# Post-norm transformer layer on one core: residual loaded in 16 tiles, and a new order of work between attention and feed-forward

**Trace summary.** How to read it: one execution, slowest core, us unless ns; L and a number is a source line. 1 busy time by engine, 2 the same in 40 slices (tenths; PEclk the granted TensorE clock), 3 DMA queues, 4 the chain that set the end, 5 groups by cost and what they waited for, 6 DMA issues and landing times.

```text
span 1076.3 us, 15066 instructions
## 1 busy us (share of the span) xinstructions
PE 1047.0 (97%) x5014; PEld 884.8 (82%) x5014; DVE 759.4 (71%) x2109; ACT 476.2 (44%) x1114; POOL 369.0 (34%) x264
## 2 busy tenths in 40 slices
PE   8999999899999999999999999979999999999997
PEld 7887888788888888888888888768887888788885
DVE  6676767688888888888888898745465355455656
ACT  6465555456555555555555465522422222222220
POOL 4254234334343434244335354431152033123101
PEclk9999999999999999999999999989999999999999
DMA  7887676756666665765574455401021011011022
GB/s 254 258 282 229 197 232 174 227 181 187 195 192 187 176 200 182 198 199 168 156 209 149 145 159 152 137 20 40 1 79 40 1 59 41 19 39 40 10 79 79
DMA packets 95614, 149.90 MB, mean 139 GB/s; under 512 B 9008, under 2 KB 60208, under 8 KB 95536
## 3 DMA queue, kind: packets, MB, share of 16 engines
q1 hardware_dynamic: 88624, 136.35, 41.9%
q10 hardware_dynamic: 6912, 12.59, 4.0%
HBM read 94.37 MB, written 54.53 MB: 138 GB/s over the span
## 4 chain that ended last, share of the span: by engine, by line
PE 84%; DVE 6%; DMA 5%; ACT 2%; issue 2%; POOL 1%; SPq 1%; POOLq 0%; DVEq 0%
PE ps L1236 63%; PE ps L1454 10%; PE ps L1272 10%; DMA aside<-turned 2%; DMA v_aside<-stage 1%; PE ps L1374 1%; ACT probs L798 1%; DVE stats L931 1%; DMA vals<-v_aside 1%; DVE turned L1038 1%; DVE probs L1060 1%; DMA probs<-in_w_v 1%; DVE probs L1027 1%; DVE qt_lo L884 0%; POOL raw L611 0%
## 5 line engine op out<-in xcount | busy, mean ns | idle before, releaser
L585 POOL TENSOR_TENSOR pt_lo<-pt_lo,pt_hi 128x512 fp32r<-128x512 f32 (+1 forms) x128 | 200.1, 1585 | 295.9 <-ACT pt_hi L741 295.0
L798 ACT ACTIVATE probs<-probs,negmax 128x128 f32<-128x128 f32 (+3 forms) x256 | 141.0, 552 | 170.1 <-DVE negmax L1065 170.1
L611 POOL TENSOR_SCALAR raw<-fraw,nthr 128x512 f32<-128x512 f32 x48 | 85.1, 1778 | 196.0 <-DVE wk_hi L964 80.0
L1236 PE MATMUL ps<-xt_hi,wa_hi 128*128 128x512 f32 x384 | 149.8, 390 | 0.8 <-DVE wa_lo L964 0.8
L1236 PE MATMUL ps<-xt_hi,wa_lo 128*128 128x512 f32 x384 | 150.2, 391 | 0.0
L1236 PE MATMUL ps<-xt_lo,wa_hi 128*128 128x512 f32 x384 | 150.0, 391 | 0.0
L1038 DVE STREAM_TRANSPOSE turned<-probs 128x256 f32<-128x256 f32 (+1 forms) x384 | 137.2, 383 | 13.1 <-DMA aside<-turned 10.8
L1272 PE MATMUL ps<-pt_hi,vals 128*128 128x512 f32 (+3 forms) x512 | 124.1, 315 | 2.7 <-DMA vals<-v_aside 2.7
L1236 PE MATMUL ps<-wd_hi,mid_hi 128*128 128x512 f32 x256 | 102.2, 399 | 5.7 <-DVE resid_late L912 5.7
L1060 DVE CUSTOM_DVE_ANT_0 probs<-ps,mask 128x256 f32<-128x256 f32 (+2 forms) x192 | 102.8, 551 | 2.7 <-PE ps L1236 0.9
L781 ACT ACTIVATE probs<-ps,scales 128x512 f32<-128x512 f32 x64 | 44.1, 689 | 135.8 <-PE ps L1236 135.7
(11 more groups left out here) (141 smaller groups left out, 2171.0 us busy)
## 6 DMA issues: line engine op xcount, KB each, us to landing
aside<-turned SPq DMA_DIRECT2D x64, 640.0 KB, 3.0
pt_lo<-aside SPq DMA_DIRECT2D x256, 160.0 KB, 3.2
v_aside<-stage SPq DMA_DIRECT2D x16, 512.0 KB, 5.4
vals<-v_aside SPq DMA_DIRECT2D x64, 128.0 KB, 3.6
resid<-in_x_t SPq DMA_DIRECT2D x16, 256.0 KB, 5.7
raw<-in_w_q SPq DMA_DIRECT2D x16, 256.0 KB, 4.7
fraw<-in_w_up ACTq DMA_DIRECT2D x16, 256.0 KB, 3.6
raw<-in_w_dense SPq DMA_DIRECT2D x16, 256.0 KB, 4.4
```

What stands on the lines that cost most here:

```text
L585: nc.gpsimd.tensor_tensor(to, to.bitcast(F32), in_quarters(pt_hi[:, :], lo, hi).bitcast(F32), ALU.subtract).then_inc(pt_split, 1)
L611: nc.gpsimd.tensor_scalar(below[m % len(below)], fraw[:, m % FRAW, :], nthr[:, which:which + 1], None, ALU.is_lt).then_inc(below_done, 1)
L798: nc.scalar.activation(t, t, ACT.Exp, bias=negmax[:, n % 2, i:i + 1], scale=SCALE, accum_out=rowsum[:, n % 2, i:i + 1]).then_inc(exp_done, 1)
L1236: last = mm(bank_ap, w, v, start=n == 0, stop=n == len(terms) - 1)
```

**Starting point.**

| what | value |
|---|---|
| profiled execution | 1078.1 us; span 1076.3 us |
| TensorE busy | 1047.0 us (97%) |
| VectorE, ScalarE, POOL busy | 759.4, 476.2, 369.0 us |
| residual loads `resid<-in_x`, 4 of 1 MB each | issued at 81.0, 130.8, 183.0, 193.4 us; 6.4 / 8.4 / 8.7 us to landing (min / median / max) |
| `aside<-turned`, 64 of 640 KB in all 64 heads | 3.0 us to landing (median) |
| passage | about 686 to 730 us |

**Computes.**

```python
q = einsum('bsh,he->bse', x, w_q).reshape(b, sq, GROUPS, HPG, KVC)
k, v = split(einsum('bsh,he->bse', x, w_kv), 2, axis=-1)        # 4 groups of 128
probs = softmax(where(causal, q @ k * KVC ** -0.5, -inf))
x = layernorm(x + (probs @ v) @ w_dense)
# ternary_quant(w): scale = mean(|w|) + 1e-8; clip(round(w / scale), -1, 1) * scale
hidden = silu(x @ wu.T) * (x @ wg.T)                            # wu, wg, wd = ternary_quant(...)
x = layernorm(x + hidden @ wd.T)
```

**Change tried.** The residual of each batch is loaded in four tiles with a semaphore each, at the heads 4 to 19, behind the head's round trip and values fetches rather than 1 MB ahead of the round trip in heads 5, 9, 13 and 14. The loads of feed-forward weights in the last group go ahead of the round trip instead of to the end of the slot. POOL's comparisons 4 and 5, and VectorE's ternary products with them, move into the last two slots; comparisons 6 and 7 go ahead of the second batch's standard deviation, and their ternary products ahead of the context evacuation. ScalarE takes the last `pt_high` ahead of `hidden_high(0, 0)` and the third normalisation behind `hidden_high(0, 3)`. TensorE takes the last values product behind two x1 transpositions.

```diff
-        end_tern = {13: 2, 14: 3}
-        below_slots = {9: 0, 10: 1, 12: 2, 13: 3}
+        end_tern = {13: (2,), 14: (3,), 15: (4, 5)}
+        below_slots = {9: 0, 10: 1, 12: 2, 13: 3, 14: 4, 15: 5}
...
-            resid_loads = {5: 0, 9: 1, 13: 2, 14: 3}
+            resid_loads = {4 + t: ((0, t),) for t in range(QT)} | {8 + t: ((1, t),) for t in range(QT)}
+            resid_loads |= {13: ((2, 0), (2, 1)), 14: ((2, 2),), 15: ((2, 3),)}
+            resid_loads |= {16 + t: ((3, t),) for t in range(QT)}
...
-                    if n in resid_loads:
-                        if g < 1:
-                            b = resid_loads[n]
-                            if b < 2:
-                                sp.wait_ge(x_split_pool, (b + 1) * KT)
-                            else:
-                                sp.wait_ge(turn_ready, turn_of["v", B - 1, QT - 1] + 1)
-                            sp.dma_start(resid_of(b), x_nat[b]).then_inc(resid_loaded[b], 16)
+                    if g > G - 2:
+                        for m in tern_loads.get(n, ()):
+                            sp.wait_ge(tern_done, m - FRAW + 1)
+                            load_ffn(m, m)
                     turn(head, head // 2, n % 2)
...
                     for k, t in fetches.get(head, ()):
                         fetch_v(k, t)
+                    for b, t in resid_loads.get(head, ()):
+                        if b < 2:
+                            sp.wait_ge(x_split_pool, (b + 2) * KT)
+                        else:
+                            sp.wait_ge(turn_ready, turn_of["v", B - 1, QT - 1] + 1)
+                        sp.dma_start(resid_of(b)[:, t, :], x_nat[b][:, t, :]).then_inc(resid_loaded[b][t], 16)
...
-                    if g > G - 2:
-                        for m in tern_loads.get(n, ()):
-                            sp.wait_ge(tern_done, m - FRAW + 1)
-                            load_ffn(m, m)
...
-            batch_one_over_std(1)
-            for m in (4, 5):
-                compare_below(m % 2, 0, m, m)
-            pt_low(G * N - 1, 1)
             for m in (6, 7):
                 compare_below(m % 2, 0, m, m)
+            batch_one_over_std(1)
+            pt_low(G * N - 1, 1)
             batch_one_over_std(2)
...
             ctx_evacuate(G * N - 2, B - 1, HPG - 2)
+            pt_high(G * N // 2 - 1, 1)
             hidden_high(0, 0)
             silu(0, 1)
-            pt_high(G * N // 2 - 1, 1)
             hidden_high(0, 1)
...
             hidden_high(0, 2)
-            normalise(2)
             silu(0, 3)
             for m in (KT + 2, KT + 3):
                 x1_high(m)
             hidden_high(0, 3)
+            normalise(2)
...
-                if n in end_tern:
-                    first_ternary(end_tern[n])
+                for m in end_tern.get(n, ()):
+                    first_ternary(m)
...
             hidden(0, 0)
-            first_ternary(4)
-            first_ternary(5)
+            first_ternary(6)
+            first_ternary(7)
             free_bank(late[G * N][0])
...
             hidden_low(0, 1)
-            first_ternary(6)
-            first_ternary(7)
...
             gate(2)
-            pv(G * N - 1, 1)
             pe.wait_ge(turn_freed, START + N_TURNS)
             for m in (KT, KT + 1):
                 x1_transpose(m)
+            pv(G * N - 1, 1)
             pe.wait_ge(tern_done, 8)
```

More of the change, by code:

```diff
@@ L236, in layer @@
         x_landed = [[sem(f"x_landed{b}{k}") for k in range(KT)] for b in range(B)]
-        resid_loaded = [sem(f"resid_loaded{b}") for b in range(B)]
+        resid_loaded = [[sem(f"resid_loaded{b}{t}") for t in range(QT)] for b in range(B)]
         turn_sent = [sem(f"turn_sent{p}") for p in range(2)]
@@ L909, in add_out @@
             def add_out(b, t, psum):
-                dve.wait_ge(resid_loaded[b], 16)
+                dve.wait_ge(resid_loaded[b][t], 16)
                 r = resid_of(b)[:, t, :]
```

**Estimate beforehand.** The prediction took TensorE, busy 97% of the span, to bound the kernel. From 1079.2 us it took 7 for the residual loads and 8 for the passage, giving about 1064 us, range 1058 to 1071.

**After the run.** Change in run time: -1.7%.

The change takes 1060.96 us (median of four runs, 1060.40 to 1063.35) against 1079.77 us before, a ratio of 0.9831 with a 95% interval of 0.9813 to 0.9849. The profiled execution took 1060.87 us, with a span of 1059.1 us.

A forecast was written before the change was run, and what follows sets the result against it.

The forecast's parts named there:

- What bounds the kernel: Whole kernel: TensorE, busy 97% of the span; time can only come from stretches where it idles or runs at lower clock.
- The residual loads: Heads with 1 MB loads ahead of the round trip: quarter loads behind it save 7 of 9.0 us.
- the first stretch: From 62 to 102 us, holding the first residual load: TensorE idles 3.5 us, counted in the 9.0 us.
- The third normalisation: Passage: put behind the last activations, it ends TensorE's 5.71 us wait and up to 3.4 us of low clock, 9.1 us.
- The new waits in the passage: Passage: later second normalisation, and last values product waiting for POOL's later split, charged 1 to 2 us.
- net 8 us: Passage: 9.1 us gained from the third normalisation, less 1 to 2 us of new waiting.
- the two terms forecast, 7 and 8: Gains of 7 us from the residual loads and net 8 us from the passage.
- the way to a slower kernel that the forecast named: Second normalisation holds TensorE 4 us, low clock 3; quarter loads delay many heads half a microsecond each: 1083 us; slower 0.03.

**Why the prediction was right.**

The main cause of the gain is two waits taken off TensorE's path. Loading the residual in 16 tiles spread over as many heads, alone, took 0.73% off the time (1069.23 against 1077.57 us); moving the third normalisation behind the last activation, alone, took off 0.68% (1070.22 us). Together with edits of the passage that, as they stand, are worth nothing that the times can show, the kernel went from 1079.77 to 1060.96 us, 18.8 us, where 15 had been forecast.

**What bounds the kernel.** The prediction said that TensorE does, and that time comes only from the stretches in which it idles or runs at the lower clock. That held. Its share of the span rose from 97% to 98%, and the idle 3.5 us from 62 to 102 us and 3.9 us from 202 to 212 us went to 0.8 and none.

**The residual loads: right size, half the mechanism.** The step was that a 1 MB load ahead of the head's round trip delays it, and that quarter loads behind the trip do not; 7 us were forecast, of 9.0 us of idle time and low clock in two stretches. From head 4 to head 60 the change is 7.4 us shorter in its profile. But the place behind the trip is not what did it. With the 16 tiles ahead of the trip the kernel took 1069.67 us, as much as with them behind. With the 1 MB loads behind the trip it took 1074.53 us: VectorE then waited 6.38 us for the residual itself, and the next head's return trip still came 7.8 us after its send. With four tiles at once ahead of it, it took 1074.88 us. In profiles at head 14, the return trip was issued 9.8 us after its send behind 1 MB, 6.9 us behind four tiles together and 4.3 us behind a single tile; with no load near, at head 12 of the kernel before, 3.0 us. So the step that failed is the reason given for the gain: it is how many bytes stand in one queue at one head. The Trainium skill, "DMA: Bandwidth & Descriptors", section "Queues, rings and completion order", says that on each DMA engine a queue's descriptors are consumed in ring order; the growing delay behind more bytes agrees with that. The same page of the Trainium skill, section "Bandwidth", advises to batch transfers to 1 MiB and more for throughput, from a table of transfers issued from GpSimd. Here, on SyncE's queue, 256 KB landed in 4.0 and 4.5 us at the median (first and last two batches) and 1 MB in 8.4 and 7.6; a quarter of the bytes takes about half the time, and yet the spread tiles win, because the queue also carries small trips that are waited for.

**From the queue to TensorE.** The forecast did not say how a late return trip reaches TensorE, and TensorE did not wait for the trip's own data. In the kernel before, VectorE may not write the next probabilities into `turned` until the last send of it has landed; it waits 4.25 us for that, makes the low part of the next group's keys (`kt`) late, and TensorE starts the scores of head 16 when that is done:

```profile
204.21 0.31 DVE L1038 STREAM_TRANSPOSE turned<-probs 128x128 f32<-128x128 f32 x1 [4.25 <-DMA aside<-turned]
...
208.03 0.67 DVE L884 TENSOR_TENSOR kt<-ps,kt 128x512 fp32r<-128x512 f32 x1
...
208.80 0.55 PE L1374 MATMUL ps<-kt,qt_hi 128*128 128x256 f32 x1 [3.86 <-issue]
```

In the first stretch TensorE waits 2.28 us for values that the queue fetches behind the return trip:

```profile
97.52 0.50 PE L1272 MATMUL ps<-pt_hi,vals 128*128 128x512 f32 x1 [2.28 <-DMA vals<-v_aside]
```

Timed at VectorE's negated row maximum of each head, from head 4 on, the change leads the kernel before by 2.5 us at head 7 and gains 6.2 us more between heads 14 and 20, of which 1.4 are lost again by head 22. The second load (head 9) held its return trip for 6.4 us and cost nothing: a late trip costs time only where what hangs on it is short of slack. The forecast had counted all 3.5 us of the first stretch as the load's, but 1.2 of them are a wait for keys at 63.87 us, ahead of the first load at 81.0. By head 7 the tiles ahead of the trip had brought 0.5 us rather than 2.5; as kernels with unchanged loads differ by up to 1.3 us there, whether the place is worth something in that stretch stays open.

**A term that was not in the sum.** The tiles behind the trip can come late for their user: in the change VectorE waits 3.86 us for the last one, and the lead over the kernel before falls from 9.8 us at head 20 to 8.4 at head 22, each with the 1.1 us from before head 4 (in a second profile of the change, from 8.6 to 8.3). With the last five tiles a head earlier this wait is gone, but the time (1061.49 us) does not tell the two apart.

**The third normalisation: right.** The step was that ScalarE's third normalisation, ahead of the evacuation of the turned tiles, keeps VectorE idle for 6.09 us, and that this ends in TensorE's wait of 5.71 us for the residual addition, with a lower clock behind it. The normalisation itself takes 2.94 us, and ScalarE sits idle for 5.67 us ahead of it, until POOL's shift for it is there. The tiles behind it need no shift, and TensorE had turned them some 3 us before:

```profile
709.12 1.03 PE L1293 MATMUL ps<-ident,resid 128*128 128x128 f32 x8
...
713.39 2.94 ACT L769 ACTIVATE resid_late<-resid_late,shift,rstd 128x512 f32<-128x512 f32 x4 [5.67 <-POOL shift L602]
```

After the change VectorE's idle time there is 1.04 us, and the wait, with the clock of 0.76 over 14 us, is gone. Its price was forecast at 9.1 us; moved alone it brought 7.3 us by the ratio. Put back into the changed kernel, the normalisation brings VectorE's wait of 6.10 us and TensorE's of 3.73 us back and takes the kernel from 1061 to 1063 us up to 1068.34 us.

**The new waits in the passage: right in kind, too small in size.** The prediction charged 1 to 2 us for a later second normalisation and a later split on POOL. TensorE waits 0.86, 1.27 and 0.60 us for just these, 2.7 us in all, and the granted clock is 0.79 over 16 us, which the sum did not charge. That most of this was paid for nothing is shown by setting the second standard deviation between the two comparisons on POOL instead of behind both, as the second comparison waited 1.66 us for its weights. This took 1057.39 us, with the clock at 1.00 through the same stretch; together with earlier late tiles it took 1058.07 us, beside 1063.43 us for the change in the same comparison, with intervals that do not meet. In the kernel before, the comparisons' own waits (1.9 and 0.8 us for ternary products) had come to as much as the new ones, which is the likely reason why the rest of the passage's edits is worth nothing that the times can show. The forecast left these waits out as well, so that its net 8 us came so near to the 8.7 us measured is in part luck: too small a charge, and too small a gain, of about the same size.

**The size of the gain.** 18.8 us by the medians, 17.2 by the spans of the two profiled executions: 15 forecast was short by 2 to 4. In the profiles, 1.1 us of it lies before head 4, where nothing is changed and other kernels differ by as much either way, 7.4 in heads 4 to 60, and 8.7 in the rest. So the two terms forecast, 7 and 8, stood; what is left over, 2.7 us, is no more than the spread from run to run. Of the way to a slower kernel that the forecast named, the low clock came about, but behind a wait of 0.86 us for the second normalisation rather than 4; and no head lost half a microsecond to its quarter load ahead of the late tile.

**What to carry to other kernels.**

Where one queue carries both bulk loads and short round trips that are waited for, spread the bulk in pieces over many turns, and give each piece its own semaphore; the place within the turn matters less than the bytes per turn, but each piece has to be ahead of its user by more than its landing time. Behind one turn's trip is ahead of the next one's. In a passage that is paced by a chain over three engines, look for the instruction that an in-order engine does too early, such as a normalisation nobody needs yet and whose input is not there yet, and put it behind what the chain waits for. When work is moved ahead of something, look at what that work itself waits for: here a comparison that waited for its weights held the deviation behind it.

**What the runs showed of the hardware that was not expected.**

A wait of under a microsecond or two can cost more than itself: in the change, TensorE idled 2.7 us in the passage, in three pieces, between two stretches at 1.00, and the granted clock was 0.79 over 16 us. The products of 512 columns then followed each other every 0.43 us, where some microseconds later it was 0.23:

```profile
692.79 0.63 PE L1268 MATMUL ps<-pt_lo,vals 128*128 128x512 f32 x1
693.22 0.63 PE L1268 MATMUL ps<-pt_hi,vals 128*128 128x512 f32 x1
...
701.10 0.39 PE L1232 MATMUL ps<-xt_hi,wa_lo 128*128 128x512 f32 x1
701.32 0.39 PE L1232 MATMUL ps<-xt_lo,wa_lo 128*128 128x512 f32 x1
```

With the waits cut to 1.5 us the clock stayed at 1.00, and the profiled rest of the kernel was 3.4 us shorter (415.9 against 419.3 us), for 1.2 us less of waiting.
